# Cross-attention and squared-ReLU FFN: FFN for two tiles at once behind the attention

## The diff under test

The last chunk of the turned probabilities and the turned x1 lie side by side in PSUM and are copied and subtracted as one "tail" (hi on ScalarE, lo on VectorE). The hidden units are computed for two tiles in even steps, as three fp32r matmuls of 256 columns per chunk, and the output rows of two tiles in odd steps, both behind the attention. The squares' high half is made by ScalarE, the squares by VectorE from PSUM, their low half by GpSimd, each for two tiles. Variances and their reciprocals are taken for two tiles at once. The wait for the reciprocal roots moves from the head of VectorE's loop to the negated maxima. Tile 12 is left over and handled alone. The diff, cut to its core:

```diff
-            def transposes_x1(t, par):
+            def transposes_x1(t, par, done):
 
                 pe.wait_ge(x1_ready, t)
                 for c in range(DCH):
-                    mm = pe.transpose(x1_turned(t - 1)[:, c * P:(c + 1) * P],
+                    mm = pe.transpose(x1_turned[:, c * P:(c + 1) * P],
                                       x1_of(t - 1, 1 - par)[:, c * P:(c + 1) * P], ident[:, :])
-                mm.then_inc(g_done, 1)
+                mm.then_inc(done, 1)
+
+            def hidden_pair():
+
+                for c in range(DCH):
+                    mm = three(paired_units, ws1_hi[:, c, :], ws1_lo[:, c, :],
+                               tail_hi[:, :, 1 + c, :], tail_lo[:, :, 1 + c, :], c == 0, c == DCH - 1)
+                mm.then_inc(hidden_ready, 2)
+
+            def rows_pair(t):
+
+                pe.wait_ge(h2lo_ready, t - 1)
+                for i in range(2):
+                    mm = three(paired_rows[i], h2_hi[:, 1 - i, :], h2_lo[:, 1 - i, :], ws2_hi[:, :], ws2_lo[:, :], True, True)
+                mm.then_inc(rows_ready, 2)
 
             def hidden(t, x1_t):
 
                 for c in range(DCH):
                     mm = pe.matmul(hidden_units(t), ws1_c[:, c, :], x1_t[:, c * P:(c + 1) * P], start=c == 0, stop=c == DCH - 1)
                 mm.then_inc(hidden_ready, 1)
...
-            def ffn(t, par):
-
-                pe.wait_ge(g_ready, t)
-                if not isinstance(t, int) or t >= 2:
-                    pe.wait_ge(relu_done, t - 1)
-                if live(t - 2, TILES):
-                    if not isinstance(t, int) or t >= 3:
-                        pe.wait_ge(y_ready, t - 2)
-                    ffn_rows(t - 2, par, f_ps[:, 0:D])
-                hidden(t - 1, g_sb)
...
             def step(t, par):
                 transposes(t, par)
+                transposes_x1(t, par, tail_done)
                 if isinstance(t, int) and t == 1:
                     pe.wait_ge(ulastlo_ready, 1)
-                    scores(t + 2, par, ((1, 0),))
-                    transposes_x1(t, par)
-                    scores(t + 2, par, ((1, 1),))
+                    scores(t + 2, par, ((1, 0), (1, 1)))
                 else:
-                    scores(t + 2, par, ((0, 0),))
-                    transposes_x1(t, par)
-                    scores(t + 2, par, ((0, 1), (1, 0), (1, 1)))
-                ffn(t, par)
+                    scores(t + 2, par)
                 attention(t, par)
+                if isinstance(t, int) and t in (1, LAST - 1):
+                    return
+                if par == 0:
+                    hidden_pair()
+                else:
+                    rows_pair(t)
...
+            pe.wait_ge(g_ready, x1_count(SINGLE))
+            hidden(SINGLE, g_sb)
+            transposes(LAST, 0, range(KC - 1))
+            rows_pair(LAST - 1)
+            pe.wait_ge(h2_ready, SINGLE + 1)
+            transposes(LAST, 0, range(KC - 1, KC))
+            transposes_x1(LAST, 0, g_done)
+            pe.wait_ge(h2lo_ready, SINGLE + 1)
+            three(late_row_banks[SINGLE], h2_hi_single[:, :], h2_lo_single[:, :], ws2_hi[:, :], ws2_lo[:, :],
+                  True, True).then_inc(rows_ready, 1)
             attention(LAST, 0)
...
+            def copy_tail(t, par):
+
+                act.wait_ge(tail_done, t + 1)
+                if chunk_alone(t):
+                    act.activation(g_sb[:, :], x1_turned, ACT.Copy).then_inc(g_ready, 1)
+                    act.activation(tail_hi[:, par, 0, :], last_turned(t), ACT.Copy).then_inc(tailhi_ready, 1)
+                    return
+                act.activation(tail_hi[:, par, :, :].rearrange("p c n -> p (c n)"), g_ps[:, PB:XO + D],
+                               ACT.Copy).then_inc(tailhi_ready, 1)
...
+            def relu_pair(t):
+                act.wait_ge(hidden_ready, t - 1)
+                act.activation(h_relu[:, :, :].rearrange("p i n -> p (i n)"), f_ps[:, 0:2 * FE], ACT.Relu).then_inc(relu_done, 2)
+
+            def hi_of_paired_squares(t):
+                wait_apart(act, relu_done, t - 1)
+                act.activation(h2_hi[:, :, :].rearrange("p i n -> p (i n)"), h_relu[:, :, :].rearrange("p i n -> p (i n)"),
+                               ACT.Square).then_inc(h2hi_ready, 2)
+
             def step(t, par):
+                units = par == 1 and not (isinstance(t, int) and t == 1)
+                if units:
+                    relu_pair(t)
                 copy_transposes(t, par)
-                copy_x1(t, g_sb)
+                copy_tail(t, par)
+                if units:
+                    hi_of_paired_squares(t)
                 exps(t + 1, 1 - par, 1)
-                relu(t - 1, 1 - par)
-                if live(t + 2, TILES):
-                    exps(t + 2, par, 0)
+                exps(t + 2, par, 0)
...
+            act.wait_ge(wsr_ready, 1)
+            act.activation(ws1_hi[:, :, :].rearrange("p c f -> p (c f)"), ws1_c[:, :, :].rearrange("p c f -> p (c f)"),
+                           ACT.Copy).then_inc(ws1hi_ready, 1)
             step(1, 1)
...
+            act.wait_ge(h2hi_ready, SINGLE)
+            relu(SINGLE, 0)
+            hi_of_squares(SINGLE)
             copy_pairs(LAST, 0)
             exps(LAST + 1, 1, 1)
...
+            def lo_of_paired_squares(t):
+                wait_apart(pool, h2_ready, t - 2)
+                pool.wait_ge(h2hi_ready, t - 2)
+                pool.tensor_tensor(h2_lo[:, :, :], h2[:, :, :], h2_hi[:, :, :].bitcast(F32), ALU.subtract).then_inc(h2lo_ready, 2)
+
+            def step(t, par, units=False):
                 normalise(t, par, 0)
                 if live(t + 2, TILES):
                     turned_x(t + 2, par)
+                if units:
+                    lo_of_paired_squares(t)
                 normalise(t, par, 1)
                 residual(t, par)
...
-                dve.tensor_tensor(pt_lo[:, :], g_ps[:, 0:KC * P], pt_hi[:, :].bitcast(F32),
+                dve.tensor_tensor(pt_lo[:, :], g_ps[:, 0:PB], pt_hi[:, :].bitcast(F32),
                                   ALU.subtract).then_inc(ptlo_ready, 1)
 
-            def lo_of_last(t):
-                dve.wait_ge(pthi_last, last_count(t))
-                dve.tensor_tensor(pt_lo[:, PB:PB + P], last_turned(t), pt_hi[:, PB:PB + P].bitcast(F32),
-                                  ALU.subtract).then_inc(ptlo_last, 1)
+            def lo_of_tail(t, par):
+                dve.wait_ge(tailhi_ready, t + 1)
+                if chunk_alone(t):
+                    dve.tensor_tensor(tail_lo[:, par, 0, :], last_turned(t), tail_hi[:, par, 0, :].bitcast(F32),
+                                      ALU.subtract).then_inc(taillo_ready, 1)
+                    return
+                dve.tensor_tensor(tail_lo[:, par, :, :], g_ps[:, PB:XO + D].rearrange("p (c n) -> p c n", c=1 + DCH),
+                                  tail_hi[:, par, :, :].bitcast(F32), ALU.subtract).then_inc(taillo_ready, 1)
...
-                dve.tensor_tensor(h2_of(t, par), h_relu[:, par, :], h_relu[:, par, :], ALU.mult).then_inc(h2_ready, 1)
-
-            def hi_of_squares(t, par):
+                dve.tensor_tensor(h2_of(t, par), hidden_units(t), h_relu[:, par, :], ALU.mult).then_inc(h2_ready, 1)
+
+            def lo_of_squares(t, par):
                 wait_apart(dve, h2_ready, t + 1)
-                dve.tensor_copy(h2_hi[:, par, :], h2[:, par, :]).then_inc(h2hi_ready, 1)
-
-            def lo_of_squares(t, par):
-                wait_apart(dve, h2hi_ready, t + 1)
-                dve.tensor_tensor(h2_lo[:, par, :], h2[:, par, :], h2_hi[:, par, :].bitcast(F32),
+                dve.wait_ge(h2hi_ready, t + 1)
+                dve.tensor_tensor(h2_lo_single[:, :], h2[:, par, :], h2_hi_single[:, :].bitcast(F32),
                                   ALU.subtract).then_inc(h2lo_ready, 1)
+
+            def squares_pair(t):
+                dve.wait_ge(relu_done, t - 1)
+                dve.tensor_tensor(h2[:, :, :], paired_units, h_relu[:, :, :], ALU.mult).then_inc(h2_ready, 2)
...
-            def step(t, par, ahead=None):
+            def step(t, par, ahead=None, pair=None):
+                one = isinstance(t, int) and t == 1
+                last_one = isinstance(t, int) and t == LAST - 1
+                if par == 0 and live(t - 4, TILES):
+                    result(t - 4, 0)
+                    result(t - 3, 1)
+                if par == 1 and ahead:
+                    stats_x(t + ahead, par)
+                if par == 1 and not one:
+                    squares_pair(t)
                 lo_of_transposes(t, par)
-                stats_x1(t - 1, 1 - par)
-                if ahead:
-                    stats_x(t + ahead, par)
-                aggregate_x1(t - 1, 1 - par)
-                if ahead:
+                lo_of_tail(t, par)
+                if par == 1 and ahead:
                     dve.wait_ge(bn1_done, t + ahead + 1)
                 maxima(t + 2, par)
-                if ahead:
+                if par == 1 and ahead:
```

(187 more changed lines are left out.)

25 lines of the change are left out of this document (11 added, 14 removed).

## The program it belongs to

```python
def attention_part(x, context, Wq, Wk, Wv, Wo, bo):
    q, k, v = ...                                   # heads of 128, q and k scaled
    attn = softmax(einsum('bqhc,bkhc->bhqk', q, k))
    return einsum('bhqk,bkhc->bqhc', attn, v).reshape(B, Tq, h * C) @ Wo + bo

def ffn_part(xf, Ws1, Ws2, W1, W2, Wr):
    out_shared = square(relu(xf @ Ws1)) @ Ws2
    prob = trunc(onehot_weighted(softmax(top_k(xf @ Wr, 2))))   # 0 unless one weight rounds to 1
    out_routed = ...                                # experts, times prob
    return out_shared + out_routed

x = x + attention_part(layernorm(x), context, ...)
x = x + ffn_part(layernorm(x), ...)
```

## Baseline

| | |
|---|---|
| time, median of 3 runs | 114.49 us (114.0 to 116.25) |
| profiled execution, its own time | 113.92 us |
| its span | 112.1 us |
| PE busy | 107.1 us (96%) |
| DVE busy | 93.3 us (83%) |
| ACT busy | 80.5 us (72%) |
| POOL busy | 66.1 us (59%) |

### One profiled run, no edit

How to read it: one execution, slowest core, us unless ns; L and a number is a source line. 1 busy time by engine, 2 the same in 40 slices (tenths; PEclk the granted TensorE clock), 3 DMA queues, 4 the chain that set the end, 5 groups by cost and what they waited for, 6 DMA issues and landing times.

```text
span 112.1 us, 3003 instructions
## 1 busy us (share of the span) xinstructions
PE 107.1 (96%) x827; PEld 102.6 (91%) x827; DVE 93.3 (83%) x311; ACT 80.5 (72%) x336; POOL 66.1 (59%) x106
## 2 busy tenths in 40 slices
PE   6998999999999899999999999999999999999980
PEld 6997999899998799999999999999999999999840
DVE  1029888559798899999999999999999999988861
ACT  4007925996939779796979788697969798898330
POOL 2005825865462765787587567757875875269624
PEclk9999999999999999999999999999999999999999
DMA  3999999970000020014004000500130040005034
GB/s 91 309 304 335 423 408 402 414 313 19 6 0 0 0 94 3 6 40 147 0 0 160 27 0 0 187 0 0 54 133 0 0 173 14 3 0 187 0 140 140
DMA packets 6535, 12.70 MB, mean 113 GB/s; under 512 B 640, under 2 KB 3200, under 8 KB 6400
## 3 DMA queue, kind: packets, MB, share of 16 engines
q1 hardware_dynamic: 6240, 12.36, 30.3%
q10 hardware_dynamic: 288, 0.26, 0.7%
HBM read 8.42 MB, written 2.10 MB: 94 GB/s over the span
## 4 chain that ended last, share of the span: by engine, by line
PE 78%; POOL 6%; DVE 5%; issue 4%; ACT 4%; POOLq 1%; ACTq 0%; DVEq 0%
PE s_ps L425 7%; PE s_ps L426 7%; PE s_ps L427 7%; PE o_ps L425 6%; PE o_ps L426 6%; PE o_ps L427 6%; PE g_ps L486 6%; PE f_ps L503 4%; PE f_ps L557 4%; PE o_ps L496 3%; POOL rstd L859 3%; PE s_ps L394 3%; PE s_ps L419 2%; PE g_ps L439 2%; DVE pt_lo L943 1%
## 5 line engine op out<-in xcount | busy, mean ns | idle before, releaser
L680 ACT ACTIVATE probs<-s_ps,neg_max,rstd 128x77 f32<-128x77 f32 x112 | 42.8, 439 | 7.7 <-DVE neg_max L918 7.7
L808 POOL TENSOR_TENSOR probs<-probs,recip 128x308 f32<-128x308 f32 x27 | 19.1, 708 | 21.3 <-DVE recip L924 21.2
L425 PE MATMUL o_ps<-u_hi,pt_hi 128*128 128x256 f32 (+1 forms) x80 | 23.8, 297 | 0.0
L680 ACT ACTIVATION_READ_ACCUMULATOR probs<-s_ps,neg_max,rstd 128x1 f32 x112 | 22.5, 201 | 0.0
L427 PE MATMUL o_ps<-u_lo,pt_hi 128*128 128x256 f32 (+1 forms) x80 | 22.4, 280 | 0.0
L426 PE MATMUL o_ps<-u_hi,pt_lo 128*128 128x256 f32 (+1 forms) x80 | 22.4, 280 | 0.0
L425 PE MATMUL s_ps<-a_hi,xt_hi 128*128 128x308 f32 x64 | 22.0, 344 | 0.0
L426 PE MATMUL s_ps<-a_hi,xt_lo 128*128 128x308 f32 x64 | 19.4, 304 | 0.0
L427 PE MATMUL s_ps<-a_lo,xt_hi 128*128 128x308 f32 x64 | 19.4, 303 | 0.0
L426 PEld LDWEIGHTS o_ps<-u_hi,pt_lo 128*128 128x128 f32 (+1 forms) x80 | 15.1, 189 | 0.0
L425 PEld LDWEIGHTS o_ps<-u_hi,pt_hi 128*128 128x128 f32 (+1 forms) x80 | 15.1, 188 | 0.1
(11 more groups left out here) (172 smaller groups left out, 253.8 us busy)
## 6 DMA issues: line engine op xcount, KB each, us to landing
xt_sb<-in_xt_p SPq DMA_DIRECT2D x4, 512.0 KB, 11.8
x_sb<-in_x_p SPq DMA_DIRECT2D x4, 512.0 KB, 12.5
x_sb<-x_tr SPq DMA_DIRECT2D x7, 256.0 KB, 2.3
out<-y_sb SPq DMA_DIRECT2D x6, 256.0 KB, 2.3
wqt_sb<-in_wq_p SPq DMA_DIRECT2D x4, 256.0 KB, 5.2
wo_sb<-in_wo_p SPq DMA_DIRECT2D x1, 1024.0 KB, 10.9
wk_sb<-in_wk_p SPq DMA_DIRECT2D x3, 256.0 KB, 3.4
wv_sb<-in_wv_p SPq DMA_DIRECT2D x1, 512.0 KB, 8.9
```

The costliest lines, as they stand in the source:

```text
L425: pe.matmul(out_ap, hi, rhs_hi, start=first, stop=False)
L680: e = act.activation(probs_of(t)[:, par, h * TK:(h + 1) * TK], s_ps[:, 2 * par + half, (h - half * H // 2) * TK:(h - half * H // 2 + 1) * TK],
L808: pool.tensor_tensor(rows, rows, recip[:, par, hs].unsqueeze(2).broadcast_to([P, H // 2, TK]), ALU.mult).then_inc(probs_ready, 1)
```

## Expected

The prediction took the matmul engine, without free time, as the bound: about 0.15 us per tile over some twelve tiles, 1.8 us, less 0.6 us, net 1.2 us, from 114.5 to 113.2 us, range 111.0 to 115.2.

## Measured

New time over old: 1.034, so slower.

The changed kernel took 118.29 us (117.63 to 118.63, 5 runs) against 114.49 us before: 1.034 times the time before, 95% interval 1.031 to 1.037. Its profiled execution took 117.63 us, with a span of 115.7 us (112.1 before).

What follows compares the result with a forecast made beforehand.

Steps and rivals of the forecast that it cites:

- the matmul engine would stay the bound: Steady stretch, 68 to 80 us: the matmul engine has no free time, busy 12.00 of 12.00 us, at 5.10 us per tile.
- VectorE's saved work be only slack: VectorE loses one rounding of 573 ns per tile and most other work on the squares; this pays only as slack.
- the matmuls would save 0.15 us a tile: Hidden-layer matmuls save 0.10 us per tile, turning x1 behind the probabilities maybe 0.05; 1.8 us over some twelve tiles.
- the start and the last tiles would cost 0.6 us: Rounding weights before step 1, and one tile's units and squares before the last two tiles' copies, cost 0.6 us.
- The strongest way to end slower: Odd steps: ScalarE's paired relu, copies and squares precede its exponentials; at 5.35 us a tile, 117.5 us; any slower end 0.16.

## Afterwards

### Why the prediction was wrong

The prediction was 113.2 us, a little faster (1.2 us off 114.5 gives 113.3, a slip that changes nothing); the time was 118.29 us, 3.4% slower than before.

The main cause is shown: the change put the edge of VectorE's loop (the branch back to its start) and the register work behind it where nothing hides them, and one more wait between the reciprocals that release GpSimd's normalising and the negated maxima, so that normalising and negated maxima began within 0.01 us of each other. With VectorE's loop alone written out, all operations and waits of the change in place, the kernel took 112.82 us, 1.1% faster than the kernel before; the same edit to the kernel before gained nothing (0.998, interval 0.995 to 1.001). By the ratios, 1.034 and 0.989, 5.2 us lie between the changed kernel and the one with its loop written out. Half of it lies in the negated maxima: with only the wait for the reciprocal roots moved back ahead of the maxima the kernel took 115.68 us, 2.6 us less, and that operation fell from 0.73 to 0.23 us in four even steps, where it now begins 0.07 us ahead of the normalising. The other half matches the idle time at the loop's edge, 0.38 to 0.56 us in each of five even steps, 2.5 us in all, which is gone with the loop written out; it was not taken out alone.

- That the matmul engine would stay the bound and VectorE's saved work be only slack: this is the step that failed. VectorE's busy time did fall, from 93.3 to 88.6 us. But in the loop a chain through ScalarE's copy, the low halves, the maxima, the negated maxima and the exponentials took 5.96 us in even steps and 5.16 in odd ones, and PE waited for VectorE's part of it (11.22 of 12 us busy, where it was 12.00). The loop's edge and the moved wait had no term in the prediction's sum; with VectorE's loop written out, which leaves neither anything to cost, 5.2 us were gone. In the kernel before, this chain had next to no room: from 44 to 96 us VectorE was busy 50.55 of 52 us, and ScalarE stood idle for 0.1 us in all ahead of its eleven copies of what PE had turned, which suggests that PE was not the only bound even without the change. The change put two results and the loop's edge ahead of the low half. With the wait already moved, cutting the results to one column (that work left out) shortened them by 0.30 us per even step and the kernel by 1.7 us.
- That the matmuls would save 0.15 us a tile: near, once VectorE does not hold them up. With VectorE's loop written out PE was busy without a gap and a step took 4.93 us against 5.12 before, 0.19 us less.
- That the start and the last tiles would cost 0.6 us: the last tiles alone cost more, as from tile 14 to the end it took 1.0 us longer than before. The first step began 0.21 us earlier, at 32.65 us; in the other kernels with the same start it began at up to 33.54 us, so what the start costs is not known. Outside the eight longer steps the steps did get shorter: steps 1 to 4 by 0.40 us in all and step 13 by 0.37.
- The strongest way to end slower was named as a loop of 5.35 us a tile on ScalarE's odd step, 117.5 us. The size was near (5.56 us a step), the place was not: in the odd step ScalarE waits 0.54 us for the negated maxima, in the even step 2.10, and what it waits for is VectorE's order. Moving the wait in even steps took away 2.6 us, and writing VectorE's loop out 5.2, with the odd step's ScalarE work unchanged in both.

What stays open: how much the results would cost ahead of the low half if they alone were taken from there whole. Cutting them to one column, with the wait left as in the change, gave 0.6 us only, not clear of the noise, since the idle time at the loop's edge grew to 0.79 us in that kernel, for a reason not found. That the changed order would beat the kernel before with the loop kept and only its edge hidden was not tried.

### What to carry to other kernels

When one engine has no idle time, ask whether another chain has none either: here VectorE was busy 50.55 of 52 us and ScalarE stood idle for 0.1 us ahead of eleven copies, and what was put into their chain showed in the time (0.30 us less per even step, 1.5 us over five, came out as 1.7). What stands first in a loop's body matters: here results with addresses from registers, behind a branch and reciprocals that had waited for ScalarE, showed their register work as 0.53 us of idle time, while the kernel before hid the same edge behind a result of 0.47 us that did not wait. If a short VectorE operation on the path stands right behind the one that releases GpSimd, let as little as possible between them, not even a wait that is long fulfilled: here a wait's record of 21 ns and register work of 65 ns together cost 0.5 us in each of four even steps, and with either gone the operation was short.

### What the runs showed of the hardware

- A VectorE operation of 8 columns took 0.73 us in place of 0.23 when GpSimd's 0.70 us normalising began within 0.01 us of it; starting 0.07 us earlier behind its predecessor (0.16 in place of 0.23 us) was enough to keep it short.
- At the edge of VectorE's loop, with a branch record of 56 ns and register work of 40 to 105 ns a piece, VectorE stood idle for 0.38 to 0.56 us where nothing hid it, the loop's first entry and its end included (up to 1.07 us in one kernel); where a result of 0.47 us lay over it, there was no idle time.
- Two VectorE operations with addresses from registers on 1 column of PSUM, 219 ns each, took 0.50 us to the next start, 0.14 us of it idle for the second's register work; on 256 columns they took 0.80 us.
